# Opening of a cross-attention kernel: query moves merged and put between K moves, shift rows cleared on ScalarE, output weight quantised later

## Chip, cores and metric

One NeuronCore of one Trainium2 chip runs the whole kernel as one program. The metric is the device time of one execution in microseconds (us).

## What is computed

The reference adds three layers to a token tensor x of 16 sequences x 64 steps x 256 features: a cross-attention, a recurrent memory layer, and a mixture of experts. Only the first matters here. Cut down, with `_qdq` an int8 fake quantisation along the last axis:

```python
def _L0_xattn_ref(x, cond, wq, bq, wkv, bkv, wp, bp):
    q = _qdq(x) @ _qdq(wq).T + bq
    kv = cond @ wkv.T + bkv
    k, v = jnp.split(kv, 2, axis=-1)
    q = q.reshape(B, N, H, Dh)
    k = k.reshape(B, M, H, Dh)
    v = v.reshape(B, M, H, Dh)
    attn = jax.nn.softmax(jnp.einsum('bnhd,bmhd->bhnm', q, k) * scale, axis=-1)
    o = jnp.einsum('bhnm,bmhd->bnhd', attn, v).reshape(B, N, C)
    return _qdq(o) @ _qdq(wp).T + bp
x = x + _L0_xattn_ref(_layernorm(x, axis=-1), ctx_2048, ...)
```

The batch B is 16, N is 64 queries, M is 1601 context rows, with 16 heads of 16 features.

## The kernel before

Everything here is in the function `attention` (line 109). It is written as one hand-ordered instruction stream for each engine, with semaphores between them; there is no planner. The order of the lines in each engine's block is the order of the work.

**Halves.** Each fp32 value that enters a matmul is split into a high fp16 half and a low fp16 half, and a product is made of three terms (`THIRDS`, line 24). The heads are taken in 8 pairs (`PAIRS`). For a pair g, `q_rows` and `kT` hold three stacked blocks of 32 rows (32 features of two heads, once for each term), 96 rows in all (`STACK`). Two more rows of `kT`, 96 and 97, are the "shift rows": they hold a constant, and with two rows of `qblk` they subtract a row's maximum inside the score matmul. They are set once for each of the two `kT` buffers: lines 335 and 347, GpSimd memsets of 2 partitions x 6404 words.

**SyncE** issues every DMA (lines 215 to 272): the weights, x, the context of batch 0, the weight `wp`, two copies of the head mask, then `reload(1, j)` (context of batch 1, once GpSimd has read that of batch 0), `move_k(0, 0, 0)`, `move_q(0)`, `move_k(0, 1, 0)`, `move_q(1)`, and `reload(2, j)`. `move_k(b, j, u)` (line 221) moves K of four pairs: 12 DMAs, three for each pair, 32 rows of 3202 bytes each. `move_q(half)` (line 235) moves the queries of 8 batches: 24 DMAs, three for each of 8 pairs, 32 rows of 1 KB each. Each move waits for the low halves of what it moves (`k_low`, `q_low`).

**GpSimd** (line 275) makes constants, clears the first shift rows (line 335), makes the low halves of the context of batch 0 (`ctx_lows`, line 286), waits for all query moves of the first half (line 341), multiplies the queries of batch 0 by the head mask (`mask`, line 276, four operations), makes the low halves of the context of batch 1 (line 344), clears the second shift rows (line 347), waits for the second half of the queries, and enters the batches.

**ScalarE** (line 354) waits for the biases (line 416), scales them, copies the turned query weight (420), makes the high halves of the K/V weight (424), the square root of the layer norm (426) and the high halves of the context (427 to 430), then the high halves of K (`project_out`, line 355) and of the queries (`q_highs`, line 411), and the projected V (line 370). At line 446, right after the first V copy (`k == KGROUPS`), it waits for the turned output weight and copies it.

**VectorE** (line 457) quantises the query weight, makes the layer norm statistics, the low halves of the K/V weight, the normalised and quantised x (`normalise`, line 77; `fake_quantise`, line 87), the low halves of K and queries (`k_lows`, `q_lows`), the high halves of the context of batch 1 (line 554), quantises the output weight (lines 555 and 556), and only then takes the row maxima of the scores of five pairs (`maximum`, line 471, `AHEAD` = 5).

**TensorE** (line 566) turns the query weight, projects K, turns the quantised x, projects the queries and the rest of K, then scores the pairs 0 to 4 of batch 0 (lines 701 to 715), with the seven V projections in between. `scores` (line 591) waits for the masked queries (`q_masked`) and the pair's K moves (`k_moved`); its third and later matmuls wait for the maxima two before (`mx_done`), since there are two score banks. After pair 0 it turns the output weight (lines 706 to 712); after pair 3 it turns the first shifts. Then come the 16 batches, in each of which keys are scored transposed, the exponent is taken, V is applied, the scores run five pairs ahead, and the next batch is projected.

Of the kernel before, what the change touches and what calls it, by code (L numbers as in the profile page):

```python
# [20 lines left out]
CI = DM // P  # L21
# [87 lines left out]
def attention(nc, io, c, t, rows_room, weights_room, bank):  # L109
# [15 lines left out]
    with ExitStack() as ctx:  # L125
# [90 lines left out]
        def _(sp):  # L216
# [3 lines left out]

            def move_k(b, j, u):

                sp.wait_ge(k_low, b * KGROUPS + (j + 1) * NCH)
                for i in range(PAIRS // CI):
                    for third, (_, part) in enumerate(THIRDS):
                        sp.dma_start(kT[u][third * PAIR_ROWS:(third + 1) * PAIR_ROWS, j * (PAIRS // CI) + i, :],
                                     k_hl[j][part][i * PAIR_ROWS:(i + 1) * PAIR_ROWS, :]
                                     ).then_inc(k_moved[j * (PAIRS // CI) + i], 16)
# [5 lines left out]

            def move_q(half):

                sp.wait_ge(q_low, CI * (half + 1))
                for g in range(PAIRS):
                    j, i = divmod(g, PAIRS // CI)
                    own = slice(512 * half, 512 * half + 512)  # L240
                    for third, (part, _) in enumerate(THIRDS):
                        sp.dma_start(q_rows[third * PAIR_ROWS:(third + 1) * PAIR_ROWS, g, own],
                                     c.q_hl[part][i * PAIR_ROWS:(i + 1) * PAIR_ROWS, j, own]).then_inc(rows_moved[half], 16)

# [14 lines left out]
            for j in range(CI):  # L259
                reload(1, j)  # L260
            move_k(0, 0, 0)
            move_q(0)
            move_k(0, 1, 0)
            move_q(1)
            for j in range(CI):
# [9 lines left out]
        def _(pool):  # L275
# [58 lines left out]
            pool.sem_inc(consts_ready, 1)  # L334
            pool.memset(k_room[0][STACK:ROWS_K, :].bitcast(F32), SHIFT_TWICE).then_inc(rows_cleared, 1)
            pool.wait_ge(rows_cleared, 1)
            for n in range(KGROUPS):
                ctx_lows(0, 0, n)
            pool.memset(v[0][:, :, :, DH:V_COLS], 1.0).then_inc(rows_cleared, 1)
            pool.wait_ge(mask_moved, 16 * (len(THIRDS) - 1))  # L340
            pool.wait_ge(rows_moved[0], 16 * len(THIRDS) * PAIRS)
            for q in range(2 * CI):
# [3 lines left out]
            pool.wait_ge(ctx_low, 2 * KGROUPS)  # L346
            pool.memset(k_room[1][STACK:ROWS_K, :].bitcast(F32), SHIFT_TWICE).then_inc(late_cleared, 1)
            pool.wait_ge(late_cleared, 1)
            pool.wait_ge(rows_moved[1], 16 * len(THIRDS) * PAIRS)
            pool.memset(v[1][:, :, :, DH:V_COLS], 1.0).then_inc(late_cleared, 1)  # L350
# [3 lines left out]
        def _(act):  # L354
# [56 lines left out]
            def q_highs(k):  # L411
                j, cols = q_part(k)
                act.wait_ge(q_ready, k + 1)
                act.activation(c.q_hl[0][:, j, cols], bank[k][:, :], ACT.Identity, bias=bq[:, j:j + 1]).then_inc(q_high, 1)

            act.wait_ge(b_in, 32)
            act.activation(bk[:, :], c.bk[:, :], ACT.Copy, scale=SPLIT).then_inc(b_scaled, 1)
# [24 lines left out]
            for k in range(CI, 2 * CI):  # L442
                q_highs(k)
            for k in range(KGROUPS, PROJ - 2):
                project_out(0, k, 0)
                if k == KGROUPS:
                    act.wait_ge(wp_turned, 1)
                    act.activation(c.wpT[:, :, :], rbank[:, :].rearrange("p (j o) -> p j o", j=CI), ACT.Copy
                                   ).then_inc(wp_moved, 1)
# [7 lines left out]
        def _(dve):  # L457
# [13 lines left out]
            def maximum(b, g, n):  # L471
                dve.wait_ge(scored, (b * PAIRS + g) * NCH + n + 1)
                h, p = divmod(g, QUAD)
                dve.tensor_reduce(mx[:, h, p, n:n + 1], score[n % 2][:, 0:COLS[n][1]], AX.X, ALU.max).then_inc(mx_done, 1)  # L474
# [78 lines left out]
            for n in range(KGROUPS):  # L553
                ctx_highs(1, 1, n, 2)
            dve.wait_ge(wp_in, 16)
            fake_quantise(dve, t, wp, wp, CI, done, wp_quant)
            for g in range(AHEAD):
                for n in range(NCH):
                    maximum(0, g, n)
                if g == QUAD - 1:  # L560
                    shifts(0, 0)
# [4 lines left out]
        def _(pe):  # L566
# [134 lines left out]
            for g in range(AHEAD):  # L701
                for n in range(NCH):
                    scores(0, g, n, 0, g == 0)
                    if n == 1 or (n == NCH - 1 and g >= QUAD - 1):
                        project(0, next(later), 0, True)
                if g == 0:
                    pe.wait_ge(wp_quant, CI)
                    for i in range(CI):
                        for o in range(CI):
                            ins = pe.transpose(rbank[:, i * DM + o * P:i * DM + o * P + P], wp[:, o, i * P:(i + 1) * P],  # L710
                                               c.ident[:, :])
                    ins.then_inc(wp_turned, 1)
                if g == QUAD - 1:
                    pe.wait_ge(wp_moved, 1)
                    turn_shifts(0, 0)
# [1433 lines left out]
```

## Time and profile before

| | before |
|---|---|
| time, median of 3 runs | 1441.02 us (1440.94 to 1441.37) |
| profiled execution, its own time | 1440.57 us |
| its span, first to last instruction | 1438.8 us |
| mean granted TensorE clock | 0.945 of full speed |
| TensorE matmuls busy | 1261.4 us (88%) |
| VectorE busy | 956.3 us (66%) |
| ScalarE busy | 655.9 us (46%) |
| GpSimd busy | 185.6 us (13%) |

The profile is of one execution. Times in it count from the start of the span. PE is TensorE's matmuls, PEld its weight loads, DVE VectorE, ACT ScalarE, POOL GpSimd, SPq SyncE's queue of instructions. A row of the timeline has the start in us, the duration in us (of the whole group if it ends in x4 and the like), engine, line, operation, written tile <- read tiles, and in brackets the idle time before it and what ended that. In the windows each engine has its busy time and, in brackets, its number of instructions. L12 is line 12 of the kernel. The attention fills roughly the first half of the span.

### The profile page before, as it was taken

The numbers are of one execution on the slowest core, as the hardware profiler recorded it, in microseconds if no ns is written. First come the engines' busy times: TensorE is split into PE (matmuls) and PEld (weight loads), VectorE is DVE, ScalarE is ACT, GpSimd is POOL, SyncE is SP. The second block draws the span as 40 slices with busy tenths as digits, with TensorE's granted clock in tenths as the row PEclk, the third lists the DMA queues.
The fourth block names the chain that finished last, engine by engine and source line by source line (L and its number), as shares of the span: only waits on it lengthen the run. The fifth ranks groups of instructions, "written<-read, shape, count | busy, mean of one in ns | idle before, by whom it ended". The sixth has DMA issues, their size and how long they took to land. (4 is left out here: it accounts for less than half of the span.)

```text
span 1438.8 us, 36575 instructions
## 1 busy us (share of the span) xinstructions
PE 1261.4 (88%) x14690; PEld 874.4 (61%) x14690; DVE 956.3 (66%) x2129; ACT 655.9 (46%) x1334; POOL 185.6 (13%) x228
## 2 busy tenths in 40 slices
PE   3589999999999999999579689981479999999997
PEld 2267777777777777777445467760445566655664
DVE  8466666666666766666569677767646666666665
ACT  3156666666566666666346312111234443444433
POOL 4232222222222222220000000100000000000000
PEclk9799999999999999999799889995579999999999
DMA  4443443443443334323200000000044344343342
GB/s 157 94 116 100 114 105 101 113 116 94 116 117 103 95 94 108 104 58 72 65 0 1 1 1 1 1 1 0 22 114 128 110 120 121 108 128 113 116 121 76
DMA packets 57013, 119.65 MB, mean 83 GB/s; under 512 B 14192, under 2 KB 27760, under 8 KB 56880
## 3 DMA queue, kind: packets, MB, share of 16 engines
q1 hardware_dynamic: 56880, 117.74, 29.9%
q8 instruction: 100, 1.64, 0.5%
q14 instruction: 33, 0.27, 0.1%
HBM read 74.94 MB, written 1.84 MB: 53 GB/s over the span
## 5 line engine op out<-in xcount | busy, mean ns | idle before, releaser
L474 DVE TENSOR_REDUCE mx<-bank 128x1 f32<-128x384 f32 (+1 forms) x512 | 283.3, 569 | 141.6 <-PE bank L601 141.0
L601 PE MATMUL bank<-kT,qblk 96*128 96x384 f16 (+1 forms) x512 | 171.6, 338 | 27.3 <-issue 22.7
L624 PE MATMUL bank<-qblk,kT 98*128 98x128 f16 (+1 forms) x1664 | 177.6, 219 | 9.2 <-ACT weights_room L382 6.8
L289 POOL TENSOR_TENSOR ctx<-rows_room,ctx 128x384 f16<-128x384 f32 (+1 forms) x128 | 121.3, 952 | 420.1 <-DVE ctx L463 413.1
L624 PEld LDWEIGHTS bank<-qblk,kT 98*128 98x128 f16 (+1 forms) x1664 | 125.2, 99 | 59.7 <-ACT qblk L387 9.6
L1902 ACT ACTIVATE hidh<-hid 128x512 f16<-128x512 f32 x96 | 60.4, 629 | 198.3 <-DVE hid L1945 198.3
L382 ACT ACTIVATE rows_room<-bank 128x384 f32<-128x384 f32 (+1 forms) x256 | 131.5, 516 | 38.7 <-PE bank L624 38.3
L382 ACT ACTIVATE weights_room<-bank 128x384 f32<-128x384 f32 (+1 forms) x256 | 129.8, 515 | 36.5 <-PE bank L624 35.7
L587 PE MATMUL bank<-wkvh,ctx 128*128 128x256 f16 (+1 forms) x832 | 144.4, 274 | 0.0
L468 DVE SCALAR_TENSOR_TENSOR kl<-bank,bk_scaled,kh 128x384 f16<-128x384 f32 (+1 forms) x128 | 80.7, 632 | 75.2 <-ACT kh L364 74.6
L581 PE MATMUL bank<-ctx,wkvh 128*128 128x384 f16 (+1 forms) x512 | 109.2, 335 | 9.0 <-POOL ctx L289 8.6
L1850 PE MATMUL bank<-xTh,wguh 128*128 128x512 f16 x384 | 115.1, 382 | 0.0
L1850 PE MATMUL bank<-xTl,wguh 128*128 128x512 f16 x384 | 115.1, 382 | 0.0
L1850 PE MATMUL bank<-xTh,wgul 128*128 128x512 f16 x384 | 114.7, 380 | 0.0
L1950 DVE TENSOR_TENSOR hidl<-hid,hidh 128x512 f16<-128x512 f32 x96 | 66.5, 693 | 66.7 <-ACT hidh L1902 66.7
L1937 DVE SCALAR_TENSOR_TENSOR upw<-bank,cw 128x512 f32<-128x512 f32 x96 | 66.4, 692 | 64.5 <-PE bank L1850 64.3
L364 ACT ACTIVATE kh<-bank,bk_scaled 128x384 f16<-128x384 f32 (+1 forms) x128 | 76.3, 596 | 72.3 <-PE bank L581 68.1
L370 ACT ACTIVATE v<-bank 128x512 f32<-128x512 f32 (+1 forms) x112 | 63.5, 567 | 98.8 <-PE bank L587 98.8
L1860 PE MATMUL bank<-wdh,hidh 128*128 128x256 f16 x384 | 104.7, 273 | 2.0 <-DVE hidl L1950 2.0
L1860 PE MATMUL bank<-wdl,hidh 128*128 128x256 f16 x384 | 104.7, 273 | 0.0
L1860 PE MATMUL bank<-wdh,hidl 128*128 128x256 f16 x384 | 104.7, 273 | 0.0
L587 PEld LDWEIGHTS bank<-wkvh,ctx 128*128 128x128 f16 (+1 forms) x832 | 83.0, 100 | 14.9 <-issue 0.5
(290 smaller groups left out, 2148.7 us busy)
## 6 DMA issues: line engine op xcount, KB each, us to landing
rows_room<-in_ctxT_dram SPq DMA_DIRECT2D x32, 800.5 KB, 5.3
kT<-kh SPq DMA_DIRECT2D x256, 100.1 KB, 2.3
cw<-cw_rows SPq DMA_DIRECT2D x192, 128.0 KB, 2.6
kT<-kl SPq DMA_DIRECT2D x128, 100.1 KB, 2.5
wgu<-in_guT_dram SPq DMA_DIRECT2D x48, 256.0 KB, 2.7
wd<-in_downT_dram SPq DMA_DIRECT2D x48, 128.0 KB, 2.6
q_rows<-v SPq DMA_DIRECT2D x48, 32.0 KB, 1.8
ctx<-in_x_dram SPq DMA_DIRECT2D x1, 1024.0 KB, 6.0
```

The lines of the kernel that those rows point to most:

```text
L289: pool.tensor_tensor(ctx_hl[u][1][:, j, c0:c0 + w], raw[:, j, c0:c0 + w], ctx_hl[u][0][:, j, c0:c0 + w], ALU.subtract).then_inc(ctx_low, 1)
L364: act.activation(k_part(k, 0), prj[:, 0:w], ACT.Identity, bias=bk[:, j:j + 1]).then_inc(k_high, 1)
L382: act.activation(prob[g % 2][:, m0:m0 + w], keyed[n % 2][:, 0:w], ACT.Exp, scale=1.0 / (4 * SPLIT * Q_SPLIT)).then_inc(exp_done, 1)
L468: dve.scalar_tensor_tensor(out=k_part(k, 1), in0=prj_bank(k, u, alone)[:, 0:w], scalar=bk[:, j:j + 1], in1=k_part(k, 0), op0=ALU.add, op1= ...
L474: dve.tensor_reduce(mx[:, h, p, n:n + 1], score[n % 2][:, 0:COLS[n][1]], AX.X, ALU.max).then_inc(mx_done, 1)
L581: ins = pe.matmul(prj[:, 0:w], c.w_hl[a][:, i, j * P:(j + 1) * P], ctx_hl[u][x][:, i, c0:c0 + w], start=(q == 0), stop=(q == len(terms) - 1))
L587: ins = pe.matmul(prj[0:rows, s * DM:(s + 1) * DM], ctx_hl[u][a][:, i, m0:m0 + rows], c.w_hl[x][:, i, DM:2 * DM], start=(q == 0), stop=(q ...
L601: pe.matmul(score[n % 2][:, 0:w], qblk[u][0:STACK, g, :, :].rearrange("p h q -> p (h q)"), kT[u][0:STACK, g, c0:c0 + w], start=True, stop= ...
L624: ins = pe.matmul(keyed[n % 2][0:rows, s * P:(s + 1) * P], kT[u][:, g, m0:m0 + rows], qblk[u][:, g, :, :].rearrange("p h q -> p (h q)"), s ...
L1850: ins = pe.matmul(dst[:, :], wgu_hl[u][a][:, i, g, :], x_hl[b][:, i, cols], start=(k == 0), stop=(k == len(terms) - 1))
L1860: ins = pe.matmul(acc[n // 2][:, (n % 2) * DM:(n % 2 + 1) * DM], hid_hl[h][a][:, k * P:(k + 1) * P], wd_hl[u][b][:, :], start=False, stop= ...
L1950: dve.tensor_tensor(hid_hl[h][1][:, :], hid[h][:, :], hid_hl[h][0][:, :], ALU.subtract).then_inc(hid_low, 1)
```

## The change

SyncE: `move_k` takes a range of pairs. K of pairs 0 and 1 is moved, then the first half of the queries, then K of pairs 2 and 3, then as before. `move_q` issues 12 DMAs in place of 24: one carries the same 32 rows for two pairs (those that come from the same rows in the two blocks j), 2 x 1 KB a row.

GpSimd and ScalarE: both clears of the shift rows leave GpSimd. ScalarE makes them as a Copy of a broadcast 1.0 scaled by the constant, into 2 x 6404 words: the first at the head of its stream, behind `consts_ready` and ahead of the wait for the biases; the second after the last high half of the queries, ahead of the first V copy.

VectorE, TensorE, ScalarE: the output weight is quantised after the maxima of pair 1 rather than ahead of those of pair 0; its transposes come after pair 2's scores rather than pair 0's; ScalarE's copy of it comes behind the third V copy rather than the first.

```diff
@@ -218,10 +218,10 @@
                 sp.dma_start(raw[:, j, :], io["ctxT"][bass.ds(b, 1), j * P:(j + 1) * P, :]
                              .rearrange("o p m -> p (o m)")).then_inc(ctx_in[j], 16)
 
-            def move_k(b, j, u):
+            def move_k(b, j, u, pairs=range(PAIRS // CI)):
 
                 sp.wait_ge(k_low, b * KGROUPS + (j + 1) * NCH)
-                for i in range(PAIRS // CI):
+                for i in pairs:
                     for third, (_, part) in enumerate(THIRDS):
                         sp.dma_start(kT[u][third * PAIR_ROWS:(third + 1) * PAIR_ROWS, j * (PAIRS // CI) + i, :],
                                      k_hl[j][part][i * PAIR_ROWS:(i + 1) * PAIR_ROWS, :]
@@ -232,15 +232,14 @@
                 sp.wait_ge(ctx_low, (b - 1) * KGROUPS + (j + 1) * NCH)
                 load(b, j)
 
-            def move_q(half):
+            def move_q(sp, half):
 
                 sp.wait_ge(q_low, CI * (half + 1))
-                for g in range(PAIRS):
-                    j, i = divmod(g, PAIRS // CI)
-                    own = slice(512 * half, 512 * half + 512)
+                own = slice(512 * half, 512 * half + 512)
+                for i in range(PAIRS // CI):
                     for third, (part, _) in enumerate(THIRDS):
-                        sp.dma_start(q_rows[third * PAIR_ROWS:(third + 1) * PAIR_ROWS, g, own],
-                                     c.q_hl[part][i * PAIR_ROWS:(i + 1) * PAIR_ROWS, j, own]).then_inc(rows_moved[half], 16)
+                        sp.dma_start(q_rows[third * PAIR_ROWS:(third + 1) * PAIR_ROWS, i::PAIRS // CI, own],
+                                     c.q_hl[part][i * PAIR_ROWS:(i + 1) * PAIR_ROWS, :, own]).then_inc(rows_moved[half], 16)
 
             sp.dma_start(wq, io["wq"].rearrange("(j p) i -> p j i", p=P)).then_inc(wq_in, 16)
             sp.dma_start(x, io["x"].rearrange("b t d -> (b t) d").rearrange("(n p) d -> p n d", p=P)).then_inc(x_in, 16)
@@ -258,10 +257,11 @@
                              ).then_inc(mask_moved, 16)
             for j in range(CI):
                 reload(1, j)
-            move_k(0, 0, 0)
-            move_q(0)
+            move_k(0, 0, 0, range(0, 2))
+            move_q(sp, 0)
+            move_k(0, 0, 0, range(2, PAIRS // CI))
             move_k(0, 1, 0)
-            move_q(1)
+            move_q(sp, 1)
             for j in range(CI):
                 reload(2, j)
             for b in range(1, BATCH):
@@ -332,21 +332,17 @@
                                                pattern=[[8, BATCH]], channel_multiplier=-1))
             pool.wait_ge(pool_done, last)
             pool.sem_inc(consts_ready, 1)
-            pool.memset(k_room[0][STACK:ROWS_K, :].bitcast(F32), SHIFT_TWICE).then_inc(rows_cleared, 1)
-            pool.wait_ge(rows_cleared, 1)
             for n in range(KGROUPS):
                 ctx_lows(0, 0, n)
             pool.memset(v[0][:, :, :, DH:V_COLS], 1.0).then_inc(rows_cleared, 1)
             pool.wait_ge(mask_moved, 16 * (len(THIRDS) - 1))
-            pool.wait_ge(rows_moved[0], 16 * len(THIRDS) * PAIRS)
+            pool.wait_ge(rows_moved[0], 16 * len(THIRDS) * (PAIRS // CI))
             for q in range(2 * CI):
                 mask(0, 0, q, True)
             for n in range(KGROUPS):
                 ctx_lows(1, 1, n)
             pool.wait_ge(ctx_low, 2 * KGROUPS)
-            pool.memset(k_room[1][STACK:ROWS_K, :].bitcast(F32), SHIFT_TWICE).then_inc(late_cleared, 1)
-            pool.wait_ge(late_cleared, 1)
-            pool.wait_ge(rows_moved[1], 16 * len(THIRDS) * PAIRS)
+            pool.wait_ge(rows_moved[1], 16 * len(THIRDS) * (PAIRS // CI))
             pool.memset(v[1][:, :, :, DH:V_COLS], 1.0).then_inc(late_cleared, 1)
             in_batches(batch)
 
@@ -413,6 +409,10 @@
                 act.wait_ge(q_ready, k + 1)
                 act.activation(c.q_hl[0][:, j, cols], bank[k][:, :], ACT.Identity, bias=bq[:, j:j + 1]).then_inc(q_high, 1)
 
+            act.wait_ge(consts_ready, 1)
+            room = k_room[0][STACK:ROWS_K, :].bitcast(F32)
+            act.activation(room, c.ones[STACK:ROWS_K, 0:1].broadcast_to([ROWS_K - STACK, room.shape[-1]]), ACT.Copy,
+                           scale=SHIFT_TWICE).then_inc(rows_cleared, 1)
             act.wait_ge(b_in, 32)
             act.activation(bk[:, :], c.bk[:, :], ACT.Copy, scale=SPLIT).then_inc(b_scaled, 1)
             act.activation(bq[:, :], c.bq[:, :], ACT.Copy, scale=Q_SPLIT).then_inc(b_scaled, 1)
@@ -441,9 +441,12 @@
                 project_out(0, k, 0)
             for k in range(CI, 2 * CI):
                 q_highs(k)
+            room = k_room[1][STACK:ROWS_K, :].bitcast(F32)
+            act.activation(room, c.ones[STACK:ROWS_K, 0:1].broadcast_to([ROWS_K - STACK, room.shape[-1]]), ACT.Copy,
+                           scale=SHIFT_TWICE).then_inc(late_cleared, 1)
             for k in range(KGROUPS, PROJ - 2):
                 project_out(0, k, 0)
-                if k == KGROUPS:
+                if k == KGROUPS + 2:
                     act.wait_ge(wp_turned, 1)
                     act.activation(c.wpT[:, :, :], rbank[:, :].rearrange("p (j o) -> p j o", j=CI), ACT.Copy
                                    ).then_inc(wp_moved, 1)
@@ -552,11 +555,12 @@
             dve.memset(keyed[1][:, (TBLOCKS - 1) * P:TBLOCKS * P], 0.0).then_inc(cleared, 1)
             for n in range(KGROUPS):
                 ctx_highs(1, 1, n, 2)
-            dve.wait_ge(wp_in, 16)
-            fake_quantise(dve, t, wp, wp, CI, done, wp_quant)
             for g in range(AHEAD):
                 for n in range(NCH):
                     maximum(0, g, n)
+                if g == 1:
+                    dve.wait_ge(wp_in, 16)
+                    fake_quantise(dve, t, wp, wp, CI, done, wp_quant)
                 if g == QUAD - 1:
                     shifts(0, 0)
             in_batches(batch)
@@ -703,7 +707,7 @@
                     scores(0, g, n, 0, g == 0)
                     if n == 1 or (n == NCH - 1 and g >= QUAD - 1):
                         project(0, next(later), 0, True)
-                if g == 0:
+                if g == 2:
                     pe.wait_ge(wp_quant, CI)
                     for i in range(CI):
                         for o in range(CI):
```

## Rows read from the trace of the kernel before

**Rows 1.** Windows: busy PE, PEld, DVE, ACT, POOL; then granted clock, DMA share, GB/s.

```profile
46.10:62.30 16.20, 0.00 (x0) 0.00 (x0) 5.71 (x18) 0.68 (x1) 0.65 (x2) 0.67 0.23 58
...
160.00:200.00 40.00, 39.20 (x708) 29.22 (x706) 27.12 (x59) 24.84 (x52) 9.93 (x13) 1.00 0.41 105
```

**Rows 2.** Timeline around TensorE's long idle: VectorE, SyncE's DMA issues, GpSimd, TensorE.

```profile
38.06 1.47 DVE L519 SCALAR_TENSOR_TENSOR v<-bank,bq_scaled,v 128x512 f16<-128x512 f32 x2
...
37.52 0.51 SPq L226 DMA_DIRECT2D kT<-kh  x1
...
45.09 15.17 SPq L242 DMA_DIRECT2D q_rows<-v  x24
...
61.65 2.33 POOL L284 TENSOR_TENSOR qblk<-q_rows,head_mask 96x256 f16<-96x256 f16 x4 [37.54 <-DMA q_rows<-v]
...
62.36 0.80 PE L601 MATMUL bank<-kT,qblk 96*128 96x384 f16 x2 [16.31 <-issue]
```

**Rows 3.** Timeline of the first 30 us: GpSimd, VectorE and ScalarE.

```profile
4.32 4.84 DVE L91 TENSOR_SCALAR qs<-amax 128x2 f32<-128x2 f32 x1
...
11.04 2.70 DVE L69 BATCH_NORM_STATS2 stat<-ctx 128x6 f32<-128x256 f32 x8
...
14.46 0.17 DVE L74 TENSOR_SCALAR var<-mv 128x8 f32<-128x8 f32 x1
...
16.22 8.04 DVE L82 TENSOR_SCALAR rows_room<-ctx,mv,rstd 128x256 f32<-128x256 f32 x8
...
27.06 2.19 DVE L96 TENSOR_SCALAR rows_room<-rows_room,qr 128x256 f32<-128x256 f32 x8
...
3.71 5.43 POOL L335 MEMSET kT<- 2x6404 f32 x1 [0.15 <-POOL batch_mask L330]
16.12 7.59 POOL L289 TENSOR_TENSOR ctx<-rows_room,ctx 128x384 f16<-128x384 f32 x8 [6.98 <-ACT ctx L430]
...
9.02 0.20 ACT L417 ACTIVATE bk_scaled<-bk 128x2 f32<-128x2 f32 x1 [6.93 <-DMA bq<-in_bqT_dram]
...
12.40 0.60 ACT L420 ACTIVATE wqT<-bank 128x512 f32<-128x512 f32 x1 [3.08 <-PE bank L675]
```

**Rows 4.** DMA issues by line: KB each, us from issue to landing.

```profile
kT<-kh SPq DMA_DIRECT2D x256, 100.1 KB, 2.3
...
q_rows<-v SPq DMA_DIRECT2D x48, 32.0 KB, 1.8
ctx<-in_x_dram SPq DMA_DIRECT2D x1, 1024.0 KB, 6.0
```

**Rows 5.** ScalarE forms of 0 to 110 us: count, busy, mean ns, idle before.

```profile
L382 ACT ACTIVATE weights_room<-bank 128x384 f32<-128x384 f32 x9 | 4.4, 490 | 1.1 <-PE bank L624 1.1
...
L387 ACT ACTIVATE qblk<-bank 2x512 f16<-2x512 f32 x2 | 1.2, 590 | 0.6 <-PE bank L610 0.6
```

**Rows 6.** Timeline of ScalarE: its first copy of a projected V.

```profile
65.76 0.60 ACT L370 ACTIVATE v<-bank 128x512 f32<-128x512 f32 x1 [18.98 <-PE bank L587]
```

**Rows 7.** TensorE alone in windows of 2 us: busy, granted clock, DMA share, GB/s.

```profile
30.00:32.00 2.00, 1.04 (x5) 0.75 0.00 0
...
50.00:52.00 2.00, 0.00 (x0) 0.87 0.20 49
```

**Rows 8.** Timeline of TensorE, the transposes of the quantised tokens.

```profile
30.96 3.62 PE L685 MATMUL bank<-ident,rows_room 128*128 128x128 f32 x16 [4.20 <-DVE rows_room L101]
```

**Rows 9.** Timeline of VectorE: first and last of the output weight's quantisation.

```profile
49.95 0.68 DVE L89 TENSOR_REDUCE amax<-rows_room 128x2 f32<-128x512 f32 x1
...
52.18 0.62 DVE L101 TENSOR_SCALAR rows_room<-rows_room,qs 128x256 f32<-128x256 f32 x2
```

**Rows 10.** Timeline of VectorE in the scoring loop: one pair's maxima.

```profile
72.79 2.09 DVE L474 TENSOR_REDUCE mx<-bank 128x1 f32<-128x384 f32 x4 [0.91 <-PE bank L601]
```

**Rows 11.** Timeline of batch 0: VectorE waits for a load, TensorE for VectorE.

```profile
88.44 0.36 DVE L463 CAST ctx<-rows_room 128x384 f16<-128x384 f32 x1 [2.10 <-DMA rows_room<-in_ctxT_dram]
...
89.32 0.34 PE L601 MATMUL bank<-kT,qblk 96*128 96x384 f16 x1 [1.21 <-DVE mx L474]
```

## The prediction, made before the changed kernel ran

> **What bounds the kernel now.** The chain of waits does not help here: followed back from the last instruction it names only the expert layer at the end. So I read windows first. In the steady part of the attention TensorE is busy 39.20 of 40 us, but from 46.10 to 62.30 us it does nothing [rows 1]. What is taken out before the steady part therefore shortens the kernel one for one, provided that nothing else is late at its start. The timeline then tells what the idle time waits for [rows 2]. TensorE's first score matmul comes at 62.36, after 16.31 us; just before it GpSimd masks the queries, after 37.54 us of waiting for the moved query rows; and the rows come late because of SyncE's own issuing: twelve K moves from 37.52 to 45.09 (0.631 us each), then 24 query moves from 45.09 to 60.26 (0.632 us each). Each move takes only about 2 us to land [rows 4]; what takes the time is the queue of issues, one behind the other.
>
> A second place lies at the very start [rows 3]. VectorE's tensor_scalar on 128x2 elements takes 4.84 us, where one on 128x8 takes 0.17 us. It ends at 9.16, and GpSimd's clear of the shift rows ends at 9.14. So this small operation stands still while the clear runs, though they share no data.
>
> I sum against the profiled execution, 1440.57 us; the median of the runs is 0.45 us above it.
>
> **Clear of the first shift rows, moved to ScalarE.** Removed is GpSimd's 5.43 us. ScalarE waited there for the biases, until 9.02 [rows 3]. Its price isn't in the trace. Near rows: 2x512 elements at the same partitions take 590 ns, 128x384 take 490 ns [rows 5], so two partitions are no worse than 128, and the slope is 100/128 = 0.78 ns an element: 0.49 + 6020 x 0.78 = 5.2 us. GpSimd's own 5.43 is the other near row; I take 5.4. The dear end is an operation that reads a broadcast operand, GpSimd's mask: 2.33 us for four of 256 elements [rows 2], 2.3 ns an element or 14.6 us. No time could be gained below 5.2. I lean on ScalarE's own rows. The clear then runs from 3.7 to 9.1, two bias scalings follow (0.3 us), and ScalarE is free at 9.4 for the turned query weight, instead of 12.40. VectorE has that weight quantised 4.84 - 0.17 = 4.67 us earlier, and its statistics, from 11.04 to 14.63 before, start when x is in: 6.0 us after its issue [rows 4], one of the first two, so by 8, and end by 11.6. GpSimd's low halves, which stand behind ScalarE's square root and first high half, would begin at 16.12 - 3.0 = 13.1, so the statistics are there in time. So ScalarE sets the pace: everything behind it comes **3.0 us** earlier, the context's low halves  and the normalisation (from 16.22) too. These two go on hindering each other: eight tensor_scalars of 128x256 take 8.04 us beside GpSimd, eight of the same size take 2.19 us without it, 0.73 us more each.
>
> **K moves of pairs 2 and 3 behind the first query move.** Six issues less ahead of it: 6 x 0.631 = **3.8 us**. The query halves must be there: VectorE writes the second at 38.06 + 1.47 = 39.5, or 36.5 when moved by 3.0, while SyncE comes to it at 34.5 + 3.8 = 38.3. No wait.
>
> **Half the query moves.** 12 issues less: 12 x 0.632 = **7.6 us**. Each now carries 64 rows of 1 KB in place of 32. The K moves carry 100 KB to the query moves' 32 [rows 4] and are issued at the same 0.63, so I take the issue as unchanged. The ends: unchanged, or doubled, which takes all 7.6 us back.
>
> First score: 62.36 - 3.0 - 3.8 - 7.6 = 47.96. The K moves of pairs 2 and 3 are issued by 49.7, of pair 4 by 51.6, well before their scores. The second half of the queries is moved by 49.7 + 18 and 12 issues less the six counted, that is by about 65; GpSimd wants it only for batch 1. GpSimd's 5.43 us for the second clear also goes, after which it only waited.
>
> **Second clear on ScalarE.** ScalarE sat idle from 46.78 until 65.76, when it copied the first projected V, 3.4 us after the first score [rows 6]. The clear would run from 43.8 to 49.2, and the first V come at 48.0 + 3.4 = 51.4, or half of the 3.4 sooner if TensorE runs at its full clock: free, by 0.5 us at the least.
>
> **Output weight quantised two pairs later.** Today it runs from 49.95 to 52.80 [rows 9] within TensorE's idle, at no cost. That cover is gone, since scoring starts at 48. In the scoring loop a pair's four maxima take 2.09 us, and VectorE waits 0.91 us for TensorE [rows 10]. Of the 2.85 us, 1.9 us therefore delay the maxima and with them the scores behind. The four transposes and ScalarE's copy move with it and cost what they cost. To this comes GpSimd: its masks end at 49.6, its eight low halves (7.59 us, rows 3) at 57.2. The quantisation starts after pair 1. The maxima from 72.79 on are the last two of pair 2 and the first two of pair 3 [rows 10]; a period of 3.00 us earlier, pair 1's last ended at 69.79 + 1.05 = 70.84, 8.5 us after the first score. Of that 0.9 us are the four transposes (16 of the same form take 3.62 us, rows 8), so it starts at 48.0 + 7.6 = 55.6. So for the last 1.6 us of GpSimd's work the two meet, and I charge two operations at 0.73, 1.5 us. Together **3.4 us lost**; the ends are 1.9 and 1.9 + 6 x 0.95 = 7.6 if each of its six tensor_scalars waits for a whole GpSimd operation. The Trainium skill (SBUF — State Buffer, "SBUF: two separate sides") says that VectorE's two-port operations and GpSimd's lock each other out for a whole instruction; its VectorE: DVE Perf Modes (tier table) leaves reductions in the single mode. By that rule the reduction passes untouched and all six others can be caught, so the rule speaks against putting this work beside GpSimd's; by it the loss here would be anywhere up to the 7.6 end, which is rival B.
>
> **TensorE's clock.** After the 4.20 us gap before the token transposes [rows 8] the mean grant from 30 to 32 us was 0.75, so it fell from 2.4 to 1.2 GHz there; in the long idle it fell between 50 and 52 [rows 7], some 5 us after the last matmul. The new gap, 43.1 to 48.0, is 4.9 us. I take it that the clock falls as before, at no change; if it doesn't, pairs 0 and 1, 7.6 us at the low clock without the transposes, take no less than their two periods of 3.00: a gain of at most 1.6.
>
> **Batch 0.** VectorE waits 2.10 us there for the third context's load, and TensorE 1.21 us for VectorE [rows 11]. That load is queued behind the second half's query moves, now finished some 19 us earlier, while batch 0 starts some 11 us earlier. **1.2 us** gained, at most 2.1.
>
> Sum: 3.0 + 3.8 + 7.6 - 3.4 + 1.2 = 12.2 us; 1440.57 - 12.2 = **1428.4 us**. A measurement of this kernel tells about 0.2%, 2.9 us, from no change.
>
> **Rivals.**
> A. *Issues cost by rows.* If 64 rows take twice as long to issue as 32, the query move is as long as before: 1428.4 + 7.6 = 1436.0. For it: the halves were never seen in this shape. Against: K moves and query moves of very different size both take 0.63 us. 7%.
> B. *The quantisation is caught by GpSimd throughout.* 7.6 lost instead of 3.4: 1432.6. For it: eight of eight normalisations were caught [rows 3]. Against: only the last 1.6 us of GpSimd's work overlap. 9%.
> C. *The clears on ScalarE are dear.* Place: ScalarE ahead of the turned weight, and again ahead of the first V. With a clear of C us the start gains 8.4 - C, and the first score comes at 42.6 + C. The second clear begins at 38.4 + C, and the first V is copied by 39.0 + 2C. The third V projection wants that buffer with pair 2, 7.6 us after the first score, at 50.2 + C, so it waits once C passes 11.2. The total gain is 17.6 - C up to there, then 28.8 - 2C: nothing is left at 14.4 us, 2.2 ns an element. At GpSimd's 2.4 ns (7.59 us for eight of some 400) C is 15.4, and the kernel ends **slower**, at 1442.6; by over 0.2% from 15.9 us on. For it: no ScalarE operation of this length and this broadcast source is shown. Against: all its rows lie near 0.8 ns. 6%, of which 4% slower by over 0.2% and 2% within.
> D. *The cuts aren't what the first score waits for.* If the masks were held by something else, such as the copies of the head mask, only the start's 3.0 us less the 3.4 would be left, and the kernel be where it is, at about 1440. But the head mask is issued ahead of every reload, and the rows name the query moves. Under 1%, inside C's share.
>
> **How the numbers follow.** The forecast case has 78%, A 7%, B 9%, C with D 6%. Its own range: down by the clock kept (1.6), no meeting with GpSimd (1.5) and the whole 2.1 in batch 0 (0.9), 1424.4, hardly all at once; up by two or three more operations caught, near 1431. With B inside, the range is 1424.5 to 1433.0, which leaves out A and C. Faster by over 0.2%: 78 + 7 + 9 = 94%; within 0.2%: 2%; slower: 4%.
>
> **What would show it.** Right: a 128x2 tensor_scalar of 0.17 us at the start; ScalarE clears of 5.2 to 5.6 us; twelve query moves in 7.6 us; first score near 48; the quantisation between pairs 1 and 2 with one or two operations near 1 us; no load wait in batch 0. Wrong: query moves issued at over 0.8 us each; clears over 7 us; a new wait of TensorE on V or on a K move in pairs 2 to 4; or a steady part whose batches no longer take the same time as before.

## The result, and the profile after

The changed kernel took 1419.61 us (median of 4 runs, 1418.29 to 1427.0) against 1441.19 us for the kernel before in the same comparison: a ratio of 0.9876, 95% interval 0.985 to 0.9903. The forecast was 1428.4, with a range from 1424.5, so the sign was right and the gain, 21.6 us, much larger than the 12.2 predicted. The profiled execution took 1420.01 us, its span 1418.3.

The opening in the timeline of the changed kernel, SyncE, GpSimd, then TensorE; these rows answer to [rows 2]:

```profile
31.72 0.51 SPq L226 DMA_DIRECT2D kT<-kh  x1
...
35.47 7.71 SPq L241 DMA_DIRECT2D q_rows<-v  x12
...
44.74 2.32 POOL L284 TENSOR_TENSOR qblk<-q_rows,head_mask 96x256 f16<-96x256 f16 x4 [23.70 <-DMA q_rows<-v]
...
45.45 0.80 PE L605 MATMUL bank<-kT,qblk 96*128 96x384 f16 x2 [5.26 <-issue]
```

Twelve query issues take 7.71 us, 0.64 each with twice the rows: the issue costs what it did. The first score is 16.9 us earlier; 14.4 were predicted. The excess is at the start: the first K move comes 5.8 us earlier, not 3.0 (over three profiles of each kernel, below, it is 4.7 to 5.8). Timeline of VectorE, ScalarE and TensorE there (to [rows 3] and [rows 8]):

```profile
4.39 0.17 DVE L91 TENSOR_SCALAR qs<-amax 128x2 f32<-128x2 f32 x1
...
12.79 6.96 DVE L82 TENSOR_SCALAR rows_room<-ctx,mv,rstd 128x256 f32<-128x256 f32 x8
...
3.62 5.54 ACT L414 ACTIVATE kT<-ones 2x6404 f32<-2x6404 f32 x1 [1.53 <-POOLq L334]
...
9.38 0.58 ACT L420 ACTIVATE wqT<-bank 128x512 f32<-128x512 f32 x1
...
26.45 2.28 PE L689 MATMUL bank<-ident,rows_room 128*128 128x128 f32 x16 [1.57 <-DVE rows_room L101]
```

The small tensor_scalar is down from 4.84 to 0.17 us, the clear costs ScalarE 5.54, and ScalarE is 3.0 us earlier, all as forecast. But the normalisation starts 3.4 us earlier and lasts 6.96 in place of 8.04, and the sixteen transposes take 2.28 in place of 3.62 us, because the idle gap ahead of them is 1.57 us, not 4.20, and the clock stays at 2.4 GHz: 3.4 + 1.1 + 1.3 = 5.8. The gap shrank because the tokens came 4.5 us earlier, while TensorE's K projections ahead of them ended only 1.9 us earlier (24.9 in place of 26.8).

The last two maxima of pair 1, the output weight's quantisation, GpSimd's low halves, and what TensorE waited (VectorE, GpSimd, then TensorE; to [rows 9]):

```profile
53.73 1.09 DVE L477 TENSOR_REDUCE mx<-bank 128x1 f32<-128x384 f32 x2 [2.32 <-PE bank L605]
54.74 0.68 DVE L89 TENSOR_REDUCE amax<-rows_room 128x2 f32<-128x512 f32 x1
...
56.97 0.62 DVE L101 TENSOR_SCALAR rows_room<-rows_room,qs 128x256 f32<-128x256 f32 x2
...
47.02 7.23 POOL L289 TENSOR_TENSOR ctx<-rows_room,ctx 128x384 f16<-128x384 f32 x8
...
58.11 0.83 PE L605 MATMUL bank<-kT,qblk 96*128 96x384 f16 x2 [1.58 <-DVE mx L477]
```

No operation is held, that is, delayed by GpSimd's work beside it (a meeting); the quantisation takes 2.85 us as before. The windows, with the columns of [rows 1], show the clock low for pairs 0 and 1:

```profile
40.00:44.00 4.00, 0.19 (x1) 0.00 (x0) 2.95 (x10) 3.75 (x2) 0.00 (x0) 1.00 0.46 105
44.00:54.00 10.00, 8.18 (x32) 4.48 (x32) 3.57 (x8) 3.66 (x3) 9.26 (x12) 0.50 0.61 139
```

Pair 1's maxima end 9.4 us after the first score; before it was 8.5 us (62.36 to 70.84), though that included the transposes of the output weight.

The batches begin at 66.34 (80.61 before), 14.3 us earlier. The load wait of batch 0 is gone [rows 11], and batch 0 up to the first copy of its output is 1.65 us shorter. Then the batches keep their pace, and ScalarE's last copy of the attention shows 16.18 us, in the kernel before and in the changed one:

```profile
698.60 0.60 ACT L395 ACTIVATE oT<-bank 128x512 f32<-128x512 f32 x1 [1.06 <-PE bank L639]
```

```profile
682.42 0.60 ACT L391 ACTIVATE oT<-bank 128x512 f32<-128x512 f32 x1 [1.06 <-PE bank L643]
```

From that copy on the span has 740.2 us left before and 735.9 after. The change touches nothing there, yet 4.3 of the 20.5 us by which the spans differ come from it.

### The profile page after: what moved, and what is told of

Its sections match the earlier page's. It is cut to its first block and busy times, and to the rows that moved or that the text cites. A ratio compares the mean times of both kernels' runs of the same rounds, so it can differ in the third digit from the quotient of the medians.

```text
span 1418.3 us, 36550 instructions
## 1 busy us (share of the span) xinstructions
PE 1259.0 (89%) x14690; PEld 868.7 (61%) x14690; DVE 950.7 (67%) x2129; ACT 666.0 (47%) x1336; POOL 174.8 (12%) x226
## 5 line engine op out<-in xcount | busy, mean ns | idle before, releaser
L605 PE MATMUL bank<-kT,qblk 96*128 96x384 f16 (+1 forms) x512 | 172.3, 339 | 15.9 <-issue 11.2
```

What stands on the lines that cost most here:

```text
L605: pe.matmul(score[n % 2][:, 0:w], qblk[u][0:STACK, g, :, :].rearrange("p h q -> p (h q)"), kT[u][0:STACK, g, c0:c0 + w], start=True, stop= ...
```

## The experiments

Below, "rest" is the span behind that last copy, and "low" the time in the rest for which TensorE's clock was granted at 1.2 GHz. "Batches" is the start of the first transposed key score.

| kernel | first score | batches | last copy | rest | low | median us | ratio to before (95%) |
|---|---|---|---|---|---|---|---|
| before | 62.36 | 80.61 | 698.60 | 740.2 | 138.1 | 1441.19 | |
| before_again | 61.94 | 79.60 | 699.73 | 735.9 | 128.4 | 1437.34 (1 run) | |
| before_third | 61.95 | 79.64 | 700.99 | 735.7 | 128.4 | 1438.40 (1 run) | |
| changed | 45.45 | 66.34 | 682.42 | 735.9 | 128.4 | 1419.61 | 0.9876 (0.985 to 0.9903) |
| again | 45.45 | 65.01 | 679.84 | 744.0 | 151.8 | 1424.02 | 0.9890 (0.9871 to 0.9908) |
| again2 | 46.34 | 67.22 | 682.92 | 736.1 | 128.4 | 1420.02 | 0.9864 (0.9840 to 0.9888) |
| undo_clears | 50.94 | 77.50 | 693.87 | 735.8 | 128.4 | 1430.55 | 0.9943 (0.9921 to 0.9965) |
| undo_merge | 53.29 | 74.17 | 693.66 | 735.7 | 128.4 | 1432.31 | 0.9968 (0.9945 to 0.9991) |
| undo_order | 49.28 | 69.25 | 685.90 | 737.6 | 136.8 | 1422.79 | 0.9884 (0.9866 to 0.9903) |
| undo_wp | 45.43 | 71.67 | 688.40 | 735.9 | 128.4 | 1426.10 | 0.9938 (0.9914 to 0.9961) |
| warm | 45.91 | 66.36 | 684.86 | 737.1 | 135.2 | 1424.80 | 0.9924 (0.9906 to 0.9941) |
| clear_later | 45.30 | 66.17 | 682.82 | 735.1 | 124.9 | 1419.60 | 0.9878 (0.9861 to 0.9894) |
| warm_before | 62.35 | 80.09 | 700.68 | 741.1 | 147.2 | 1438.62 | 1.0016 (0.9996 to 1.0036) |
| best | 45.62 | 71.79 | 687.07 | 744.2 | 151.8 | 1429.02 | 0.9906 (0.9879 to 0.9934) |
| best_warm | 45.84 | 71.49 | 689.30 | 736.7 | 131.8 | 1427.75 | 0.9916 (0.9882 to 0.9949) |
| apart | 43.70 | 61.30 | 678.31 | 734.6 | 125.0 | 1418.49 | 0.9852 (0.9828 to 0.9876) |

**again, again2, before_again, before_third**: the two kernels unchanged.

> The changed kernel once more, unchanged. Theory: the gain up to the end of the attention (16.2 us in the profile) is fixed, so ScalarE's last copy of the attention starts at 682.4 us again, within 0.3; what follows it (735.9 us of the span, 4.4 less than in the kernel before) depends on where TensorE's clock rises and falls in the memory layer and the router, so in this profile it can be anywhere from 735 to 744 and the grants there stand at other places. Rival: the rest is fixed too, 735.9 within 0.5, and the change itself took the 4.4 us out of it.

> The changed kernel a third time, on the same chip as apart. Theory: attention's last copy at 680 to 682.5, the rest between 734 and 745, median within 0.3% of 1440 less 16. Rival (the first comparison's 21.6 us is the size): median below 1420.

> The kernel before once more, unchanged. Theory (what follows the attention varies by where TensorE's clock falls and rises there, with no cause in the kernel): ScalarE's last copy of the attention at 698.6 within 1.5 us, the rest anywhere from 734 to 745. Rival (the rest belongs to the kernel): 740.2 within 1 us.

> The kernel before a third time, unchanged, so that its rest has as many looks as tell a spread from a level. Theory as for before_again: the rests of three profiles spread over more than 2 us, and those of the changed kernel and its variants (735.1 to 744.0 so far) overlap with them. Rival: all three lie at 740 to 741, above all but one of the changed kernel's, and the change did shorten what follows the attention.

The rest is no property of the kernel: 735.7 to 740.2 for the one, 735.9 to 744.0 for the other, and over all profiles it goes with the time at the low clock (128.4 us: 735.7 to 736.1; 151.8 us: 744.0 and 744.2). From execution to execution the clock falls and rises at other moments, in the same kernel too. The runs of the kernel before spread over 9 us in the comparison of again (1432.9 to 1441.9). So the median gain was 21.6, 15.6 and 20.0 us in three comparisons, while the last copy comes at 698.6 to 701.0 in three profiles of the one and at 679.8 to 682.9 in three of the other, 18.0 us apart on the mean. The 4.3 us of the first pair of profiles were luck; the tight times of before (1440.94 to 1441.37 in the first three runs) hid that. The bands given for the last copy were too narrow: again came 2.6 us early, before_third 2.4 late, again2 0.4 later than its upper end. The median of again2, 1420.02, stands at the edge of its rival. The rival of again (a fixed rest) and those of before_again and before_third (740 to 741) fell. In both later profiles of before, batch 0 takes 46.8 and 46.6 us to the first copy of its output, not 43.3 (changed: 41.7, 41.8, 42.3): the load wait was longer (3.2 and 3.7 us, not 2.1), and the clock fell with it. Waits of before_again, and TensorE's windows (busy, clock, DMA share, GB/s):

```profile
DVE ctx L463 <- DMA rows_room<-in_ctxT_dram: 3.2, 1, 3.2
```

```profile
88.00:90.00 2.00, 0.58 (x2) 0.66 0.90 365
90.00:92.00 2.00, 2.00 (x7) 0.50 0.05 13
```

So the removed load wait is worth 3.6 us on the mean (46.8, 46.6, 43.3 less the changed kernel's three) and not the 1.2 of the term.

The four runs that undo one part each delay the last copy by 11.5 (undo_clears), 11.2 (undo_merge), 3.5 (undo_order) and 6.0 us (undo_wp). That is 32 us in sum, against 18 for the whole change: a part undone alone can meet what the other parts have moved, so these are not shares of the gain.

**undo_clears**: both clears back on GpSimd, where the kernel before has them.

```diff
+            pool.memset(k_room[0][STACK:ROWS_K, :].bitcast(F32), SHIFT_TWICE).then_inc(rows_cleared, 1)
+            pool.wait_ge(rows_cleared, 1)
...
-            act.activation(room, c.ones[...].broadcast_to(...), ACT.Copy, scale=SHIFT_TWICE).then_inc(rows_cleared, 1)
```

> Both clears back on GpSimd, all else as changed. Theory (VectorE's small tensor_scalar stands still while GpSimd's clear runs, and the whole start hangs on it): the 128x2 tensor_scalar takes 4.8 us again, the first score comes 5.8 us later, at 51.3; the second clear now stands where the output weight is quantised, so one of its tensor_scalars stands still for up to 5 us as well, and the batches begin 10 to 11 us later than the changed kernel's 66.3, total about 1430. Rival (the clear only delays GpSimd's own work, which has slack): first score within 1 us of 45.5, total within 2 us of the changed kernel.

The theory held: first score 5.5 us later, batches 11.2 later than the changed kernel's 66.3. Timeline of undo_clears, VectorE at the start, then VectorE and GpSimd at the quantisation:

```profile
4.38 4.79 DVE L91 TENSOR_SCALAR qs<-amax 128x2 f32<-128x2 f32 x1
...
60.03 5.63 DVE L96 TENSOR_SCALAR rows_room<-rows_room,qr 128x256 f32<-128x256 f32 x2
...
59.83 5.43 POOL L347 MEMSET kT<- 2x6404 f32 x1
```

Two tensor_scalars that take 0.62 us elsewhere take 5.63 here, beside a clear on other data. Of the 11.2 us, 5.5 are the start, for which the prediction counted 3.0. The other 5.7 come almost whole from the second clear (5.0 on these two operations). They are no gain over the kernel before, where that clear, at 71.25, stood beside row maxima alone and held none of them; with the new timing, moving it was needed.

**undo_merge, undo_order**: 24 query issues a half; all K moves of the first four pairs first.

```diff
-                for i in range(PAIRS // CI):
+                for g in range(PAIRS):
+                    j, i = divmod(g, PAIRS // CI)
```

```diff
-            move_k(0, 0, 0, range(0, 2))
+            move_k(0, 0, 0)
             move_q(sp, 0)
-            move_k(0, 0, 0, range(2, PAIRS // CI))
```

> 24 query issues for each half in place of 12, all else as changed. Theory (cost is per issue, 0.63 us each): first score 12 x 0.63 = 7.6 us later, near 53.0; batches begin 7 to 8 us later, total about 1427. Rival (issue time grows with rows carried): the single issues fall to about 0.32 us, first score within 1 us of 45.5.

> All twelve K moves of the first four pairs ahead of the first query move, all else as changed. Theory: six issues more ahead of the first score, 3.8 us later, near 49.3; total 3 to 4 us more. Rival (the queries' low halves or the masks are what ends last): less than 1 us.

The first scores came as both theories say: 7.8 us later with 24 issues (0.5 of it from a K move that starts at 32.26) and 3.8 us later with six issues more ahead. The batches come 7.8 and 2.9 us later than the changed kernel's 66.3. The total of undo_merge was missed: 1432.31 us, not 1427. Its second half of query moves also has 24 issues, and the load of the third context, queued behind them, is late again. Waits of undo_merge in batch 0:

```profile
DVE ctx L467 <- DMA rows_room<-in_ctxT_dram: 4.1, 1, 4.1
```

Batch 0 takes 46.4 us there, not 41.7, and the last copy comes 11.2 us later. So the merge also gives the gain of the batch 0 term. By its times undo_order can't be told from the changed kernel (1422.79, again 1424.02 in the same comparison); the 3.5 us stand in the profile alone.

**undo_wp**: the output weight's quantisation, transposes and copy where the kernel before has them.

```diff
+            dve.wait_ge(wp_in, 16)
+            fake_quantise(dve, t, wp, wp, CI, done, wp_quant)
             for g in range(AHEAD):
                 for n in range(NCH):
                     maximum(0, g, n)
-                if g == 1:
...
```

> Output weight quantised ahead of pair 0's maxima, turned after pair 0 and copied behind the first V, as in the kernel before; all else as changed. Theory (an engine lock with GpSimd, and a small uncovered part): VectorE would quantise from 44.2, GpSimd's four masks start at 44.7, so several of the six tensor_scalars are held for up to 0.6 us each; pair 0's maxima start 2 to 3 us late (48 to 49 in place of 45.97), part of which pair 0's slow clock hides, and the insertion between pairs 1 and 2 (1.8 us in the changed kernel) is gone. Batches begin at 65 to 67, total within 1.5 us of the changed kernel: moving the output weight was worth about nothing. Rival (the move was needed once the idle time was gone): batches begin 2.9 us or more later.

Theory wrong by size, rival right: batches 5.3 us later. Timeline of undo_wp, one VectorE operation and the GpSimd operations beside it:

```profile
45.96 0.17 DVE L93 RECIPROCAL qr<-qs 128x2 f32<-128x2 f32 x1
...
46.16 6.36 DVE L96 TENSOR_SCALAR rows_room<-rows_room,qr 128x256 f32<-128x256 f32 x1
...
47.01 6.28 POOL L289 TENSOR_TENSOR ctx<-rows_room,ctx 128x384 f16<-128x384 f32 x7
```

One tensor_scalar of 0.35 us stood for 6.36 us while GpSimd ended two masks and ran six low halves, back to back. It didn't get its turn at the end of the first.

**warm, warm_before**: matmuls that compute nothing used, to keep TensorE's clock up.

```diff
+            for n in range(24):
+                pe.matmul(rbank[:, :], c.w_hl[0][:, 0, 0:P], c.w_hl[0][:, 0, 0:512], start=True, stop=True)
             later = iter(range(KGROUPS, PROJ))
```

```diff
+            for n in range(18):
+                pe.matmul(bank[0][:, :], c.w_hl[0][:, 0, 0:P], c.w_hl[0][:, 0, 0:512], start=True, stop=True)
             for n in range(TILES):
                 pe.wait_ge(y_quant, n + 1)
```

> The changed kernel with 24 matmuls of 512 columns into a bank that nobody reads, in TensorE's idle time ahead of the first score. Theory (the low clock after that idle time costs the first pairs): no grant of 1.2 GHz in the opening, pair 2 starts at 51.5 to 52 (54.44 and 52.87 in the two profiles of the changed kernel), batches begin 63.5 to 64.2 (66.34 and 65.01). Rival (the pairs are held by VectorE's maxima): batches begin no earlier than 65.0.

> The kernel before with 18 matmuls of 512 columns in TensorE's idle time ahead of the token transposes (26.8 to 31.0 us). Theory (1.3 us of the changed kernel's start came from TensorE keeping its high clock there): the sixteen transposes take 2.3 us in place of 3.6, SyncE's first K move starts at 36.2 in place of 37.5, the first score comes at 61.1. Rival (the transposes were faster because the tokens came in another rhythm, not by the clock): K move at 37.5.

warm: pair 2 starts at 51.62 as expected, but the batches begin at 66.36, as without it. The quantisation, now at 51.9, met GpSimd's last low halves (4.1 us in place of 2.85), TensorE waited 2.86 us for it, and its clock then fell later, about 58. So the theory failed, and the rival's number came by a cause that it did not name. TensorE in warm:

```profile
56.56 0.83 PE L605 MATMUL bank<-kT,qblk 96*128 96x384 f16 x2 [2.86 <-DVE mx L477]
```

This doesn't show the low clock to be free: one loss took the place of another. In apart, below, the clock keeps its high level, and the stretch from the first score to the batches takes 17.6 us, against 20.9, 19.6 and 20.9 in the three profiles of the changed kernel, which have 8.8, 4.7 and 8.7 us of low clock there. warm_before: the transposes took 1.91 us, not 3.62, and the first K move came at 36.63, 0.9 earlier (the added matmuls ended 0.7 us late); the clock's share of the start is real. One K issue of 1.47 us then took the gain away, and the first query move started at 45.07 as before [rows 2].

**clear_later**: the first clear behind the high halves of the context.

> ScalarE's first clear moved behind its eight high halves of the context, all else as changed. Theory (in the changed kernel that clear is what ScalarE's chain starts with, and the chain sets the start): the square root comes at 11.0 to 11.3 in place of 12.31, the first K move at 30.4 to 30.7 in place of 31.72, batches begin 1.0 to 1.3 us earlier. Rival (the biases, which landed at 9.0, or x set the start anyway): K move within 0.3 us of 31.7; or later than that, if the high halves of K now wait for the clear.

The rival held: K move at 31.56, 0.16 earlier. The bias scaling, which stands ahead of everything else, waits for its load until 9.01, and the clear had ended at 9.16. So the first clear on ScalarE was almost free.

**best, best_warm, apart**: a shorter queue ahead of the first score, with and without a meeting of VectorE and GpSimd. best is

```diff
-            move_k(0, 0, 0, range(0, 2))
+            move_k(0, 0, 0, range(0, 1))
             move_q(sp, 0)
-            move_k(0, 0, 0, range(2, PAIRS // CI))
+            move_k(0, 0, 0, range(1, PAIRS // CI))
```

with the clear of clear_later and the two bias scalings behind `w_high`; best_warm adds 12 matmuls as in warm; apart has this diff and, from the changed kernel,

```diff
             for k in range(CI):
                 q_lows(k)
+            for n in range(KGROUPS):
+                ctx_highs(1, 1, n, 2)
...
+            pool.wait_ge(ctx_high, 2 * KGROUPS)
+            for n in range(6):
+                ctx_lows(1, 1, n)
             pool.wait_ge(mask_moved, 16 * (len(THIRDS) - 1))
```

> The changed kernel with three moves more: the first clear behind ScalarE's high halves of the context, the bias scalings behind the high halves of the K/V weight (so that ScalarE no longer sits until the biases land at 9.0), and K of pair 0 alone, in place of pairs 0 and 1, ahead of the query moves. Theory (the start hangs on ScalarE's chain, which now hangs on the biases; each issue ahead of the first score costs 0.63): square root at 11.0 (12.3), first K move at 30.4 to 30.7 (31.7), first score 1.2 + 1.9 = 3.1 us earlier, at 42.3 to 42.5; pair 1's K lands at 44.5, before its scores; batches begin 2.5 to 3.5 us before the changed kernel's 65.0 to 66.3. Rival (pair 1 waits for its K, or VectorE's quantisation now meets GpSimd's low halves): batches begin less than 1.5 us earlier, or later.

> The kernel of the run best, with 12 matmuls of 512 columns into a bank that nobody reads in TensorE's idle time ahead of the first score. Theory: TensorE's clock stays at 2.4 GHz through pairs 0 and 1, pair 2 starts 1.2 to 2.8 us earlier than in best; but the quantisation then starts while GpSimd still makes low halves, and one or two of its tensor_scalars are held for about 0.6 to 1.2 us each, as in the run warm, so the batches begin within 1 us of those of best. Rival (no meeting): the whole 1.2 to 2.8 us arrive at the batches.

> The changed kernel, with K of pair 0 alone ahead of the query moves, and with VectorE's casts of the next context moved ahead of the low halves of K (from 41.9 to about 33.7 us) and GpSimd's first six low halves of that context ahead of the masks, after all eight casts. So no VectorE operation of the opening that a GpSimd operation can hold runs beside one. Theory (best lost because its casts ran into the masks and were held for 2, 4.4 and 2 us, not because of the shorter queue): first K move at 31.7 as in the changed kernel, first score 1.9 us earlier at 43.5, casts 2.3 us in all, quantisation 2.9 us, TensorE's idle time ahead of the first score 1 to 2 us and so no fall of its clock, batches begin at 61 to 62.5 (66.3 and 65.0), attention ends 3 to 4.5 us earlier. Rival (with less queue ahead something else ends last, such as the masks or pair 1's K): batches begin at 64 or later.

best failed twice. ScalarE was 1.0 us earlier (square root at 11.27), but TensorE then finished its K projections sooner and sat idle 4.31 us: the clock fell, the transposes took 3.52 us, the normalisation 7.85, and the K moves began at 33.38, 1.7 us later. And VectorE's casts now stood beside the masks. Timeline of best, TensorE, then VectorE:

```profile
26.93 3.52 PE L689 MATMUL bank<-ident,rows_room 128*128 128x128 f32 x16 [4.31 <-DVE rows_room L101]
...
43.60 9.47 DVE L466 CAST ctx<-rows_room 128x384 f16<-128x384 f32 x8
```

Eight casts take 2.29 us in the changed kernel, where they end at 44.17 and the masks begin at 44.74: it misses this meeting by 0.6 us. best_warm lost the same way: its batches begin at 71.49, near those of best as expected, but it was the casts that were held (9.48 us), and not the quantisation (2.85 us). apart takes the meeting away and keeps the shorter queue. Timeline of apart, VectorE, GpSimd, TensorE:

```profile
33.61 2.30 DVE L469 CAST ctx<-rows_room 128x384 f16<-128x384 f32 x8
...
35.99 5.40 POOL L289 TENSOR_TENSOR ctx<-rows_room,ctx 128x384 f16<-128x384 f32 x6 [14.92 <-DVE ctx L469]
42.99 2.33 POOL L284 TENSOR_TENSOR qblk<-q_rows,head_mask 96x256 f16<-96x256 f16 x4 [1.60 <-DMA q_rows<-v]
...
43.70 0.48 PE L608 MATMUL bank<-kT,qblk 96*128 96x384 f16 x2 [1.48 <-issue]
```

First score at 43.70, no fall of the clock in the opening, batches at 61.30: the theory's numbers. The order of the moves is that of best, where the same stretch from the first score to the batches takes 26.2 us, not 17.6; so the held casts, and not a late K of pair 1, made best slow. The last copy of apart, 678.31, is the earliest of all, 1.5 to 4.6 us ahead of the changed kernel's three. It is 3.4 us ahead on the mean, less than at the batches, since batch 0 waits 1.6 us for the third context's load again. Its median, 1418.49, against 1420.02 for the changed kernel on the same chip, is 0.1% less, with intervals that overlap: better in the profile, not shown so by the times.

## Why the prediction was wrong

The measured 1419.61 us lies below the range. Two steps failed: the start, a term of 3.0 us that measured 5.8, and the rest of the kernel behind the attention, taken to shift unchanged, which was 4.3 us shorter by luck. Without that luck the 18 us of the attention give some 1422.5 us, still below 1424.5.

- **Start** (3.0): the term that was mis-sized first. It measured 5.8 in the first pair of profiles, 5.3 on the mean of three (K move at 37.52, 37.10, 37.10 before; 31.72, 31.73, 32.40 changed). I followed ScalarE's chain, which gave exactly its 3.0, and let everything else follow it rigidly. VectorE got 0.4 us further ahead. Before, GpSimd held all eight operations of the normalisation, the first for 0.96 and the last for 1.52 us; now the first is through in 0.41 and the last in 1.00 (1.1 us less). And the shorter idle gap kept the clock (1.3 us). again2 shows that this last part is not safe: its clock fell at 27.7, and its first K move came at 32.40. Nor does the 1.1 belong to the change alone: in before_again the normalisation took 7.62 us, not 8.04.
- **Idle time and issue queue** (3.8 and 7.6): right. Undoing them moved the first score by 3.8 and 7.8 us; the issue cost did not grow with rows. The queue term in the profile is 11.1, since the issues saved 11.3 and the masks began 0.2 us later behind the last of them.
- **Clear on ScalarE** (5.4): 5.54 and 5.53, not in the way of anything. Rival C fell.
- **Quantisation** (3.4 lost, 1.5 of it for two held operations): TensorE waited 1.6 us for it, and no operation was held. That was luck too. GpSimd's low halves ended (54.25) 8.8 us after the first score (9.2 forecast), but the quantisation began only 9.3 us after it, not 7.6, because pairs 0 and 1 were slow. In warm, where they were not, three of its operations were held; in again one was, by 0.24 us. Rival B did not occur, but its price was set too low: its premise, that a held operation waits for one GpSimd operation, is wrong (undo_wp).
- **Clock** (no change): it fell as assumed, but it stayed low for 8.8 us from the first score, not 6.1 as before. Pairs 0 and 1 took 9.4 us for the 7.6 of the forecast, against 6.1 at the high clock in apart. "At most 1.6" was too small for what the clock is worth. In the sum this was hidden by the smaller cost of the quantisation: the whole stretch lost 2.6 us where 3.4 were charged.
- **Batch 0** (1.2, at most 2.1): 1.65 in the first pair, 3.6 on the mean of three, because in two of them the wait also let the clock fall.
- **Everything behind the attention**: taken to shift one for one. It moved by 4.3 us in the first pair. The range had no term for it. It should have: two stretches of about 40 us at the low clock around 1000 us, and shorter ones elsewhere, stand in the trace of before.

In the first pair of profiles this adds up: 12.2 + 2.5 (first score, 16.9 for 14.4) + 0.8 (scoring, 2.6 lost for 3.4) + 0.45 (batch 0) + 0.3 (later batches) + 4.3 (the rest) = 20.5, the difference of the spans. About 18 us at the end of the attention belongs to the change.

## What to carry to other kernels

Before costing a move of work between engines, list for each stretch which VectorE operations read and write only SBUF, and what GpSimd runs beside them (held here were tensor_scalars and casts, not reductions): here the same 0.35 us operation cost 0.35 or 6.36 us, which outweighs the moved work itself. A shorter queue can lose if it brings such operations together, so take the meeting apart first. Where the clock falls and rises in later stages, give the range a term for it, and compare kernels by a mark in the profile (here the last copy of the attention) as well as by their times.

## What the runs showed of the hardware that was not expected

VectorE's held operation can wait for a whole row of GpSimd operations: 6.36 us in undo_wp, with GpSimd's in between ending every 0.6 to 1.0 us, and 8.11 us for three casts in best. In the normalisation the two alternate, one for one: there each of VectorE's held operations takes 1.0 to 1.1 us (only the last 1.5) and ends 0.15 us after one of GpSimd's. The Trainium skill (SBUF — State Buffer, "SBUF: two separate sides") says that a pair of SBUF ports, which the two engines share, goes to whichever starts first, for its whole instruction. The traces agree for a single clear (4.79 us, undo_clears) and show more than one instruction where GpSimd's next one is ready. Which of the two patterns comes when was not tried. Not held were a reduction (0.68 us beside low halves, warm) and a reciprocal on 128x2 elements (0.17 us beside a mask, undo_wp). A ScalarE copy of 2 x 6404 broadcast elements took 5.54 us, 0.87 ns an element. A single DMA issue of SyncE took 1.47 us in warm_before where its neighbours took 0.6, and 29 of the 432 K and query issues of before took over 1.2 us; the cause stays open.
